# An attention and expert layer on one core: an fp32 first lot, two sets of second-stage moments, bf16 bias sums

**Trace summary.** How to read it: one execution, slowest core, us unless ns; L and a number is a source line. 1 busy time by engine, 2 the same in 40 slices (tenths; PEclk the granted TensorE clock), 3 DMA queues, 4 the chain that set the end, 5 groups by cost and what they waited for, 6 DMA issues and landing times.

```text
span 324.5 us, 14527 instructions
## 1 busy us (share of the span) xinstructions
PE 305.0 (94%) x5853; PEld 285.1 (88%) x5853; DVE 234.8 (72%) x818; ACT 197.8 (61%) x459; POOL 124.2 (38%) x181
## 2 busy tenths in 40 slices
PE   3999999999999999999999999999999999999960
PEld 2789899989999998999999999997899889999950
DVE  3866668777887876887787787879778457777650
ACT  3956756655665566657646665665649877766610
POOL 2717111313233132322313233134652636764543
PEclk9999999999999999999999999999999999999995
DMA  6999500100010010001001000000100100110000
GB/s 200 324 322 397 202 8 8 31 8 20 3 36 18 4 37 3 20 2 34 21 4 34 4 18 14 12 18 18 29 19 27 43 10 25 34 44 16 27 17 16
DMA packets 11696, 17.30 MB, mean 53 GB/s; under 512 B 1488, under 2 KB 7792, under 8 KB 11120
## 3 DMA queue, kind: packets, MB, share of 16 engines
q1 hardware_dynamic: 10096, 13.22, 12.8%
q0 software_dynamic: 1536, 3.17, 3.2%
HBM read 10.05 MB, written 6.33 MB: 50 GB/s over the span
## 4 chain that ended last, share of the span: by engine, by line
PE 89%; DVE 2%; issue 2%; POOL 2%; ACT 1%; DMA 1%; POOLq 0%; SPq 0%; DVEq 0%
PE ps_p L1255 30%; PE ps_p L1487 9%; PE ps_m L1404 9%; PE ps_o L1507 9%; PE ps_o L1321 6%; PE ps_o L1334 5%; PE ps_s L1298 5%; PE ps_t L1398 4%; PE ps_t L1310 4%; PE ps_t L1350 2%; PE ps_m L1350 2%; POOL rstd L546 1%; DMA w_full<-in_L_attn_w_qkv_dram 1%; PE ps_s L1249 1%; DVE expo L1187 1%
## 5 line engine op out<-in xcount | busy, mean ns | idle before, releaser
L450 POOL TENSOR_TENSOR og<-num,rden 128x512 f32<-128x512 f32 x32 | 33.6, 1049 | 126.5 <-DVE num L793 126.5
L579 ACT ACTIVATE expo<-ps_p 128x512 f32<-128x512 f32 x64 | 38.5, 601 | 52.1 <-PE ps_p L1255 52.1
L766 DVE SCALAR_TENSOR_TENSOR qk<-expo,relu 128x512 f32<-128x512 f32 x64 | 44.1, 706 | 16.1 <-ACT relu L580 15.8
L1255 PE MATMUL ps_p<-xt_hi,w_hi 128*128 128x256 f32 x128 | 40.2, 314 | 2.2 <-DVE w_lo L1030 2.2
L1487 PE MATMUL ps_p<-xt_all,w_now 128*128 (+1 forms) x312 | 41.1, 276 | 0.6 <-ACT xt_all L661 0.6
L580 ACT ACTIVATE relu<-ps_p 128x512 f32<-128x512 f32 x64 | 38.8, 606 | 0.0
L1487 PEld LDWEIGHTS ps_p<-xt_all,w_now 128*128 128x128 f32 x312 | 37.9, 192 | 0.8 <-ACT w_now L654 0.8
L1255 PE MATMUL ps_p<-xt_lo,w_hi 128*128 128x256 f32 x128 | 36.8, 287 | 0.0
L1255 PE MATMUL ps_p<-xt_hi,w_lo 128*128 128x256 f32 x128 | 36.7, 287 | 0.0
L585 ACT ACTIVATE v<-ps_p 128x512 f32<-128x512 f32 x32 | 19.2, 600 | 25.0 <-PE ps_p L1255 23.2
L1255 PE MATMUL ps_p<-w_hi,xt_hi 128*128 128x256 f32 (+1 forms) x96 | 33.5, 349 | 0.7 <-ACT relu L580 0.5
(11 more groups left out here) (210 smaller groups left out, 835.7 us busy)
## 6 DMA issues: line engine op xcount, KB each, us to landing
lots<-rows_all SPq DMA_DIRECT2D x4, 1032.0 KB, 10.6
w_tab<-in_L_ffn_W_dram SPq DMA_DIRECT2D x1, 2048.0 KB, 10.3
x_in<-in_L_attn_x_dram SPq DMA_DIRECT2D x8, 128.0 KB, 2.9
w_full<-in_L_attn_w_qkv_dram SPq DMA_DIRECT2D x8, 128.0 KB, 3.1
x_res<-in_L_attn_x_dram SPq DMA_DIRECT2D x16, 64.0 KB, 1.9
w_full<-in_L_attn_w_qkv_dram SPq DMA_DIRECT2D x2, 256.0 KB, 4.4
w_full<-in_L_attn_w_gate_dram SPq DMA_DIRECT2D x2, 256.0 KB, 4.7
wo<-in_L_attn_w_out_dram SPq DMA_DIRECT2D x1, 512.0 KB, 5.6
```

Source lines behind the costliest of these rows:

```text
L450: nc.gpsimd.tensor_tensor(og[:], num[:], rden[:].broadcast_to([P, 2 * LOT, HD]), ALU.mult).then_inc(og_ready, 1)
L579: nc.scalar.activation(expo[f % 2][:], ps_p[f % 2][:], ACT.Exp)
L766: nc.vector.scalar_tensor_tensor(qk[:, LOT * g + f, :, :, :].rearrange("p a b t -> p (a b t)"), expo[f % 2][:], 1.0, relu[f % 2][:], ALU.m ...
L1255: last = nc.tensor.matmul(dst, lhs, rhs, start=(i == 0), stop=(i == 2))
```

**Old kernel.**

| what | value |
|---|---|
| time, median of 3 runs | 325.5 us (325.39 to 326.35) |
| the profiled execution: its time, its span | 326.48 us, 324.5 us |
| TensorE busy | 305.0 us (94%) |
| VectorE busy | 234.8 us (72%) |
| ScalarE busy | 197.8 us (61%) |
| GpSimd busy | 124.2 us (38%) |
| chain that ended last, by engine | TensorE 89%, VectorE 2%, GpSimd 2%, issue 2%, ScalarE 1%, DMA 1% |
| last rows of the first lot made (VectorE) | 14.08 us after the start of the span |
| TensorE busy in 10.00 to 17.50, in 17.50 to 24.00 | 6.62 of 7.50 us, 6.38 of 6.50 us |
| VectorE busy in 17.50 to 24.00, in 24.00 to 31.00 | 4.24 of 6.50 us, 4.33 of 7.00 us |

**Computes.**

```python
# layer 1: linear attention, 16 heads of 64, causal, with a gate
qkv = (x @ w_qkv).reshape(b, t, 3, H, D)
q, k, v = qkv[:, :, 0], qkv[:, :, 1], qkv[:, :, 2]
gate = sigmoid((x @ w_gate).reshape(b, t, H, D))
q = elu(q) + 1.0
k = elu(k) + 1.0
k_cum = cumsum(k, axis=1)
kv = cumsum(k[..., None, :] * v[..., :, None], axis=1)
numerator = einsum('bthj,bthij->bthi', q, kv)
denominator = einsum('bthj,bthj->bth', q, k_cum)
out = numerator / (denominator[..., None] + 1e-06) * gate
x = layernorm(x + out.reshape(b, t, H * D) @ w_out)
# layer 2: each row goes to experts h and h + 1 (mod 8), each with weight 1/2
h = mod(x[:, :2].sum(axis=1).astype(int32), 8)
for e in range(8):                       # w is 1/2 for e in {h, h + 1}, else 0
    acc += w[:, None] * (maximum(x @ W1[e] + b1[e], 0.0) @ W2[e] + b2[e])
x = layernorm(x + acc)
```

**Patch.** The q/k, value and gate products of the first lot are taken in fp32 from the weights as they land, with one unrounded turned copy of x (`xt_whole`). Its four q/k products go to four banks, its values to two, and its gates come after the first sums. Transposes of the identity run on TensorE before and after x is turned. The rounded weights are then wanted later: two sets are still rounded on ScalarE, six on GpSimd, and VectorE makes four of the eight remainders inside the first two units. The biases are split in three bf16 parts, which GpSimd spreads in six steps, one in each of six halves; a bias sum is three bf16 products in place of one in fp32. The second stage has two sets of moments, the last three tiles are finished later, and the scatter of tile 14 moves behind the deviation of tile 15. Names of semaphores are left out of the diff.

```diff
...
         rstd = sb("rstd", [P, 1])
+        mv2 = [sb(f"mv2_{i}", [P, 2]) for i in range(2)]
+        veps2 = [sb(f"veps2_{i}", [P, 1]) for i in range(2)]
+        rstd2 = [sb(f"rstd2_{i}", [P, 1]) for i in range(2)]
         veps = sb("veps", [P, 1])
...
-        b2_by_tile = w_full[:, 0:4, :].rearrange("p a (b d) -> p (a b) d", d=D)
+        b2_by_tile = [sb_part.rearrange("p a (t d) -> p (a t) d", d=D)
+                      for sb_part in (w_full[:, 2 * i:2 * i + 2, :].bitcast(BF16) for i in range(3))]
+        b2_left = sb("b2_left", [P, D])
+        b2_parts = [sb(f"b2_part{i}", [P, D], BF16) for i in range(3)]
         expert_weight = sb("expert_weight", [P, TILES, E])
-        expert_weight_t = sb("expert_weight_t", [P, P])
+        expert_weight_t = sb("expert_weight_t", [P, P], BF16)
...
+        xt_whole = xt_all[:, 0:3, :].rearrange("p t d -> p (t d)").rearrange("p (b d) -> p b d", b=B)
         state = [[sb(f"state{b}", [P, PAIRS, VW]) for b in range(B)], states(xt_all)]
...
         bias_banks = (ps_s[0], ps_s[1], ps_m, ps_s[0])
+        first_qk = (ps_p[0], ps_p[1], ps_o[0], ps_o[1])
+        first_v = (ps_p[0], ps_m)
...
-        W_ORDER = (0, 1, 4, 6, 2, 3, 5, 7)
+        ROUNDED = (2, 3, 5, 7, 4, 6)
...
-            for i in (4, 6, 5, 7):
-                pool.wait_ge(w_in[i], 16)
-                nc.gpsimd.tensor_copy(w_hi[:, i, :], w_full[:, i, :]).then_inc(w_hi_vg_ready, 1)
+            for i in ROUNDED:
+                pool.wait_ge(w_in[i], 32 if i < GROUPS else 16)
+                nc.gpsimd.tensor_copy(w_hi[:, i, :], w_full[:, i, :]).then_inc(w_hi_late_ready, 1)
...
                 divide(2 * m)
+                if m == 2:
+                    split_biases()
+                if 3 <= m < 9:
+                    spread_biases((m - 3) // 2, (m - 3) % 2)
+            def split_biases():
+                pool.wait_ge(b2_in, 16)
+                nc.gpsimd.tensor_copy(b2_parts[0][:], b2_rows[:]).then_inc(b2_split, 1)
+                for i in range(2):
+                    pool.wait_ge(b2_split, 2 * i + 1)
+                    nc.gpsimd.tensor_tensor(b2_left[:], (b2_left if i else b2_rows)[:], b2_parts[i][:], ALU.subtract).then_inc(b2_split, 1)
+                    pool.wait_ge(b2_split, 2 * i + 2)
+                    nc.gpsimd.tensor_copy(b2_parts[i + 1][:], b2_left[:]).then_inc(b2_split, 1)
+            def spread_biases(i, upper):
+                pool.wait_ge(w_ready, 8)
+                if upper:
+                    pool.wait_ge(b2_spread, 2 * i + 1)
+                    nc.gpsimd.affine_select(out=b2_by_tile[i], in_=b2_by_tile[i], compare_op=ALU.is_ge, fill=0.0, base=E - 1,
+                                            pattern=[[E, TILES], [0, D]], channel_multiplier=-1).then_inc(b2_spread, 1)
+                else:
+                    pool.wait_ge(b2_split, 5)
+                    nc.gpsimd.affine_select(out=b2_by_tile[i], in_=b2_parts[i][:].unsqueeze(1).broadcast_to([P, TILES, D]),
+                                            compare_op=ALU.is_ge, fill=0.0, base=0, pattern=[[-E, TILES], [0, D]],
+                                            channel_multiplier=1).then_inc(b2_spread, 1)
...
-            pool.wait_ge(b2_in, 16)
-            pool.wait_ge(w_ready, 8)
-            nc.gpsimd.affine_select(out=b2_by_tile, in_=b2_rows[:].unsqueeze(1).broadcast_to([P, TILES, D]),
-                                    compare_op=ALU.is_ge, fill=0.0, base=0, pattern=[[-E, TILES], [0, D]],
-                                    channel_multiplier=1).then_inc(b2_spread, 1)
-            pool.wait_ge(b2_spread, 1)
-            nc.gpsimd.affine_select(out=b2_by_tile, in_=b2_by_tile, compare_op=ALU.is_ge, fill=0.0, base=E - 1,
-                                    pattern=[[E, TILES], [0, D]], channel_multiplier=-1).then_inc(b2_spread, 1)
             half(0, 1)
...
+                i = k % 2
                 pool.wait_ge(mv2_ready, k + 1)
-                nc.gpsimd.tensor_tensor(veps[:], mv[:, 1:2], eps[:], ALU.add).then_inc(veps2_ready, 1)
+                nc.gpsimd.tensor_tensor(veps2[i][:], mv2[i][:, 1:2], eps[:], ALU.add).then_inc(veps2_ready, 1)
                 pool.wait_ge(veps2_ready, k + 1)
-                nc.gpsimd.tensor_tensor(rstd[:], veps[:], minus_half[:], ALU.pow).then_inc(rstd2_ready, 1)
+                nc.gpsimd.tensor_tensor(rstd2[i][:], veps2[i][:], minus_half[:], ALU.pow).then_inc(rstd2_ready, 1)
...
-            SCATTERED = (0, 0, 1, 1, 2, 3, 4, 6, 7, 8, 9, 10, 12, 13, 14, 15, 16)
+            SCATTERED = (0, 0, 1, 1, 2, 3, 4, 6, 7, 8, 9, 10, 12, 13, 14, 14, 16)
...
                 i = 4 * lot + f
+                bank = first_qk[f] if lot == 0 else ps_p[f % 2]
                 act.wait_ge(pe_qk, i + 1)
                 after(act, qk_ready, i - 1)
-                nc.scalar.activation(expo[f % 2][:], ps_p[f % 2][:], ACT.Exp)
-                nc.scalar.activation(relu[f % 2][:], ps_p[f % 2][:], ACT.Relu).then_inc(exp_done, 1)
-            def values(lot, g, b):
+                nc.scalar.activation(expo[f % 2][:], bank[:, :], ACT.Exp)
+                nc.scalar.activation(relu[f % 2][:], bank[:, :], ACT.Relu).then_inc(exp_done, 1)
+            def values(lot, g, b, bank=None):
...
                 nc.scalar.activation(v1[b][:, 8 * g:8 * g + 8, 0:HD],
-                                     ps_p[b][:].rearrange("p (h d) -> p h d", d=HD), ACT.Copy).then_inc(v_ready, 1)
+                                     (ps_p[b] if bank is None else bank)[:, :].rearrange("p (h d) -> p h d", d=HD),
+                                     ACT.Copy).then_inc(v_ready, 1)
...
                 exps(0, f)
-                if f % 2:
-                    weights(2 + f // 2)
             act.wait_ge(ones_set, 2)
             for b in range(B):
-                values(0, 0, b)
+                values(0, 0, b, first_v[b])
+            keys(0)
             for b in range(B):
                 gates(0, 0, b)
-            keys(0)
             act_registers = [act.alloc_register(f"act_plan{i}") for i in range(2)]
...
-                dve.wait_ge(*((w_hi_ready, i + 1) if i < GROUPS else (w_hi_vg_ready, (4, 6, 5, 7).index(i) + 1)))
+                dve.wait_ge(*((w_hi_ready, i + 1) if i < 2 else (w_hi_late_ready, ROUNDED.index(i) + 1)))
                 nc.vector.tensor_tensor(w_lo[:, i, :], w_full[:, i, :], w_hi[:, i, :].bitcast(F32), ALU.subtract).then_inc(w_ready, 1)
...
                                            ALU.subtract, ALU.add).then_inc(causal_set, 1)
+            dve.wait_ge(pe_xt, 1)
+            nc.vector.tensor_copy(xt_whole[:, :, 0:P], turned).then_inc(xt_first, 1)
+            nc.vector.tensor_copy(xt_whole[:, :, again], turned[:, :, 0:HD]).then_inc(xt_first, 1)
             split_hi(0)
             split_lo(0)
-            low_weights(0)
-            low_weights(1)
             rows(0, 0, 0)
             rows(0, 0, 1)
-            low_weights(4)
             rows(0, 0, 2)
-            low_weights(6)
             rows(0, 0, 3)
             low_weights(2)
+            dve.wait_ge(causal_set, 1)
+            mask(0, 0)
             low_weights(3)
-            dve.wait_ge(causal_set, 1)
             low_weights(5)
             low_weights(7)
-            mask(0, 0)
             for r in range(NR):
...
                     unit(r, g, b)
+                    if r == 0 and g == 0:
+                        low_weights((0, 4)[b])
+                        low_weights((1, 6)[b])
             denominator(UNITS - 1)
...
-                after(dve, y2_ready, t)
+                after(dve, y2_ready, t - 1)
                 dve.wait_ge(stats2_ready, t + 1)
-                v.bn_aggr(mv[:], stats[:]).then_inc(mv2_ready, 1)
+                v.bn_aggr(mv2[t % 2][:], stats[:]).then_inc(mv2_ready, 1)
...
                 dve.wait_ge(rstd2_ready, t + 1)
-                v.tensor_scalar(xt_all[:, t, :], acc[:, t, :], mv[:, 0:1], rstd[:, 0:1], ALU.subtract, ALU.mult).then_inc(y2_ready, 1)
+                v.tensor_scalar(xt_all[:, t, :], acc[:, t, :], mv2[t % 2][:, 0:1], rstd2[t % 2][:, 0:1], ALU.subtract, ALU.mult).then_inc(y2_ready, 1)
...
                     hidden(2 * u + 1)
-                if 0 < i <= PROMPT:
+                if 0 < i <= PROMPT or i == TILES - 2:
                     finish(i - 1)
...
                     add(2 * u - 1, min(i + 1, MIXED), pair[1])
-                if PROMPT <= i < TILES:
+                if PROMPT <= i < TILES - 3:
+                    finish(i)
+                if i == TILES - 1:
+                    finish(i - 1)
                     finish(i)
...
                     pe.wait_ge(exp_done, i - 1)
-                if f == 0 and g == 0:
+                if f == 0 and (g == 0 or r == 0):
                     pe.wait_ge(xt_ready, r + 1)
...
                 if m == 0:
+                    pe.wait_ge(w_ready, 4 if b else 2)
+                if m == 1:
                     pe.wait_ge(w_ready, 8 if b else 6)
...
                         rank(m - 3, u + 1)
+                    if m == 2:
```

(55 more changed lines are left out.)

**After the run.** The edit cost 0.85% of the run time.

The changed kernel took 329.25 us (median, 328.71 to 329.55) against 325.75 us for the kernel before beside it. The ratio is 1.0085, with a 95% interval of 1.0053 to 1.0116: slower by 0.85%, clear of the interval. The profiled execution has a span of 326.7 us against 324.5 us.

The account below looks back on a forecast made before the run. The prediction took TensorE to bound the kernel from the first units to the last job. Its terms, -1.8 + 0.5 - 0.4 + 0.3 - 1.5 = -2.9 us, gave 322.6 us, range 320.6 to 324.5.

Parts of the forecast that it names:

- the units are bound by TensorE: From the first units to the last job TensorE bounds the kernel, so time won before or after shows fully.
- The spreads: Six bias spreads on GpSimd, about 2 us each, fit between two divisions; 0.3 us allowed as cost.
- The start: First lot in fp32 needs no rounded weights; last rows near 11.8, first unit near 15.7: 1.8 us won.
- The four weight remainders: VectorE makes them inside the first two units, 2.7 us, of which 0.5 us reaches TensorE.
- The bias sums: Two pairs at 1.06 us each; three bf16 passes save about 0.2 us a pair: 0.4 us.
- The end: Two sets of moments bring the last add near 314 and start the last scatter about 1.5 us earlier.
- The strongest way to the slower side: First lot at half pace, all 2.7 us of moved remainders and slower bias sums on the path: 327 us; slower 0.05.

**Why the prediction was wrong.**

The main cause of the slower time is a pair of pauses in TensorE's instruction supply, 2.0 and 1.4 us long, in the 18th and the 24th of the 32 units of the first stage. At both, the next 16,384-byte block of TensorE's program landed only when TensorE had no instruction of the block before left. The change takes ten instructions out of TensorE's program ahead of the units, which moves the borders of these blocks. With only five transposes (ten instructions) put back the kernel took 325.35 us instead of 329.25, and with a whole block of 128 transposes the pauses came back, to go again with 133 (343.15 and 338.11 us). The second cause is the six spreads of the biases on GpSimd, which held up VectorE: with the transposes put back and the spreads also cut to one tile of sixteen the kernel took 322.83 us, 2.5 us less than with the transposes alone. The two are not fully apart: with the spreads alone cut, the first pause went too, at unmoved borders, and the second stayed (326.26 us).

- The step that failed and turned the sign: that the units are bound by TensorE, so that time won ahead of them shows fully. In the kernel before, TensorE never waited between 45 and 225 us by more than 0.2 us at a time, and the sum had no term for its own instruction supply. The two pauses cost 3.9 us by the run with five transposes, more than the 2.9 us that the sum forecast to win and more than their own 3.4 us. The Trainium skill, "Runtime: NRT & Kernel Launch", "Instruction fetch mechanics", says that instructions come in 16 KiB blocks of 256 and that the cost of crossing a border is mostly hidden. The size agrees with the 16,384 bytes here; between 45 and 225 us the cost was hidden at all borders but two, and those two decided the sign.
- The spreads were to cost 0.3 us, since they fit between two divisions on GpSimd. Here a term was mis-sized: they fit there, but not beside VectorE. An instruction of VectorE that takes 0.33 us alone took 2.18 us beside a spread of 2.00 us and ended 0.08 us after it. Six of them added some 10 us to VectorE, and about 2.0 us reached the end (from the 6th to the 19th unit the kernel with the transposes put back goes from 1.64 us ahead of the kernel before to 0.31 us behind it). The Trainium skill, "SBUF — State Buffer", "Who interferes with whom", says that GpSimd and certain VectorE instructions share a pair of ports, held for a whole instruction, so that the loser fully blocks; this trace agrees, with the 2.18 us beside the 2.00.
- The start was to win 1.8 us, with the first unit near 15.7 and the last rows near 11.8. In the trace of the changed kernel they came at 15.11 and 10.90, 2.3 us before the old start. The mechanism was right, and the size hung on the clock: the trace's records of the granted clock begin with the full one (2.4 GHz) at 5.19 us, after TensorE had turned the identity since 1.73, and at 9.57 in the kernel before, in which it stood idle from 3.79 to 5.98. With five transposes more, with the spreads cut, and with both, the full clock came at 7.3 to 7.9 and the first unit at 15.8 to 16.3, which is a gain of 1.1 to 1.6 us.
- The four weight remainders moved into the first units were to cost 0.5 us. In the trace of the changed kernel 1.76 of the 2.3 us are left by the 6th unit, so 0.5 us are lost; in the three other traces just named it is nothing, nothing and 0.7 us. No run left the remainders out, so their own share is not shown.
- The bias sums were to save 0.4 us: two pairs took 0.76 and 0.75 instead of 1.06 us each, 0.6 us.
- The end was to win 1.5 us, with the last scatter brought forward by the two sets of moments: the last scatter came 1.9 us later than before and the last full product 3.6 us later, so 1.7 us were won. The change also finishes the last three tiles later and moves one scatter, and no run took these apart.
- The strongest way to the slower side was put down to half-pace products at the start and the moved remainders. Neither brought the slower time: the first lot ended early, and at most 0.7 us were lost between the first unit and the 6th.

Without the two losses the kernel took 322.83 us, near the forecast of 322.6 us, which allowed the spreads 0.3. Part of that is luck: in its trace the start and the moved remainders together won 0.8 us where 1.3 were forecast, and the bias sums and the end 2.3 where 1.9 were.

What stays open is why the fetch of a block starts late for some borders. In the traces the late fetches begin inside the run of small products behind the waits of a unit, and the timely ones ahead of it, among the projections and the transposes beside them. That fits a fetch which is released only when the sequencer has got past a wait, but no run tested it.

**What to carry to other kernels.**

Where TensorE's program is thousands of instructions long and it issues short ones back to back, a change of a few instructions far ahead can open or close pauses behind it, here of 1.4 to 2.0 us. When a change ends slower than its parts add up to, look for "issue" waits in the middle of dense work, set the instruction queue's packets beside them, and try a few filling instructions in an idle place before giving up the change. Such a filling holds for one version of the program: the next edit ahead of the border moves it again. And work for GpSimd is to be placed by what VectorE does beside it, not by GpSimd's own idle time. Two remedies suggest themselves, and no run tried either: cutting it into short instructions, or putting it where VectorE reads PSUM. For the second there is one sign: beside the second of the two spreading selects of the kernel before, at 28.69, the masking of the scores, which reads PSUM, took its usual 0.69 us.

**What the runs showed of the hardware.**

TensorE stood still for 1.33 to 1.44 us after the late block had landed, at all five pauses of the traces (141.65 to 143.09 and 185.42 to 186.75 in the changed kernel), so a late fetch costs more than its own transfer. The pauses stand whole multiples of 256 instructions apart, and at each the block landed with no instruction left to run; where it landed 15 instructions or more ahead there was none. Ten instructions of padding in a program of some 12,000 moved the time by 3.4 to 5.0 us in three pairs of kernels. And a pause of 1.69 us could cost more than itself: in the kernel with 128 transposes the granted clock fell behind it to 1.2 GHz for 3.4 us.
